# GpSimd makes all 128 gathers of a head, SyncE and ScalarE fetch no rows, and a unit's gathers signal on two semaphores

## The chip, the cores and the metric

The kernel runs on one core of one Trainium2 chip. The metric is the time of one execution on the device in microseconds; 10164.97 us is the median of three executions of the kernel before. The profile is of a further execution, with its own time. Engines are named as in the profile: PE is TensorE's matmul and PEld its weight load, DVE is VectorE, ACT ScalarE, POOL GpSimd, SP SyncE; a q behind a name (SPq, ACTq) marks what the engine's sequencer issues.

## The reference, cut to what matters

A graph attention layer over 8 batches of 1024 tokens with 128 features is followed by an attention whose keys and values come out of a large table. For each token and each of 8 heads, 16 rows of the table are chosen by their scores, and the weighted sums of these rows are the token's key and value:

```python
    x = x + _L0_gnn_ref(_layernorm(x), adj, L0_gnn_W, L0_gnn_a)
    # then, on the layernorm of x:
        q = (x @ Wq).reshape(b, n, HEADS, DIM) * DIM ** (-0.5)
        kv_scores, indices = _pk(x, Wq_pk, pk_keys)        # the 16 best of 128 * 128, per token and head
        ind = indices + offsets[None, None, :, None]
        k = jnp.einsum('bnhk,bnhkd->bnhd', kv_scores, keys_table[ind])
        v = jnp.einsum('bnhk,bnhkd->bnhd', kv_scores, values_table[ind])
        sim = jnp.where(causal, jnp.einsum('bihd,bjhd->bhij', q, k), neg)
        out = jnp.einsum('bhij,bjhd->bhid', jax.nn.softmax(sim), v)
    x = x + out_reshaped @ Wo
```

The table has 8 x 16384 rows. Key and value of a row stand side by side, 256 floats or 1 KB. The whole computation looks up 8 x 1024 x 8 x 16 = 1,048,576 rows.

## The kernel before, in words

A unit is one tile of 128 tokens for one head: 8 batches x 8 heads x 8 tiles make 512 units. In the code n counts heads over all batches (0 to 63) and t is the tile (0 to 7); unit u is n * 8 + t. The five engines run their own programs, and semaphores with running counts order them.

For a unit, VectorE chooses 16 table rows for each token (choose_sets, choose_sums, choose_rows) and leaves their numbers in idx; this is done one head ahead, so that the choice for head n + 1 is interleaved with the sums for head n. GpSimd then makes the gathers (line 345): one indirect DMA fetches the k-th row of all 128 tokens into ring[:, t % 4, k, :]. The ring has four slots; before the gathers of a unit GpSimd waits for idx_ready of that unit and for rows_summed of the unit four back (lines 358 and 359).

The weighted sum of the 16 rows is divided. Rows 0 to 7 go to TensorE (weigh, line 654): eight products with diagonal matrices that ScalarE makes of the weights (line 435). Rows 8 to 15 go to VectorE (add_row, lines 915 and 918), which then adds TensorE's part (sum_rows, line 929) and signals rows_summed. Behind it come the turn of the keys, the scores, the softmax and the two products of the attention (lines 666 to 713), and VectorE adds the head's result to acc (line 1058). One row of the graph layer for the next batch is worked on in each head (graph_edges and the others; its edge steps stand at lines 847 and 860).

Three of the eight units of a head, t = 0, 3 and 7 (SETS), have a sixteenth row that GpSimd does not gather, from head 1 on. VectorE writes the byte address of that row of each token to far_at (line 1002). SyncE (t = 3 and 7: far_begin, far_fetch) or ScalarE (t = 0: near_begin, near_fetch) turns the 128 addresses into one line by a small DMA, loads them into registers and issues 128 DMAs of 1 KB, one a token (lines 292 and 481), into the tile far. VectorE waits for far_dma before it uses it. So GpSimd makes 128 gathers in head 0 and 125 in each of the other 63. SyncE also loads x for a later batch and stores the results, between its fetches.

All gathers of a unit signal on one semaphore, rows_dma[t]. TensorE and VectorE both wait until all of them have landed (lines 647 and 1079).

Head 0 is made differently: a first loop over the tiles (lines 1027 to 1042) has the graph rows of batch 0, the choice for head 0 and the sums of its units 0 to 5; its units 6 and 7 are summed in the loop that follows.

Of the kernel before, what the change touches and what calls it, by code (L numbers as in the profile page):

```python
# [5 lines left out]
ALU = mybir.AluOpType  # L6
# [5 lines left out]
U8 = mybir.dt.uint8  # L12
# [11 lines left out]
KV_BYTES = 4 * KV  # L24
# [8 lines left out]
FAR = (3, 7)  # L33
NEAR = 0
NEAR_ROWS = (0, 20, 20, 20, 20, 16, 16, 16)
SETS = FAR + (NEAR,)
FAR_ROW = TOPK - 1
LOADED = 32
# [8 lines left out]
def gat_and_product_key_attention(nc, x, adj, W, WT, a, WqpkT, keysT, Wq, table, Wo, out):  # L47
    with ExitStack() as ctx:
# [64 lines left out]
        far = sb("far", [P, len(SETS), KV])  # L113
        far_at = sb("far_at", [P, len(SETS)], U32)
        far_row = sb("far_row", [1, len(SETS), P], U32)
# [34 lines left out]
        rows_dma = [sem(f"rows_dma{t}") for t in range(UNITS)]  # L150
        far_row_dma = [sem(f"far_row_dma{t}") for t in SETS]
        far_dma = [sem(f"far_dma{t}") for t in SETS]
# [62 lines left out]

        table_bytes = table.bitcast(U8).rearrange("r d -> (r d)")

        def gathered(n, t):

            return n * (TOPK - (t in SETS)) * 16 + TOPK * 16  # L220

# [22 lines left out]
        @block.sync  # L244
        def _(sp):
            sp.dma_start(xin[:], x[0].rearrange("(t p) d -> p t d", p=P)).then_inc(x_dma, 16)
            sp.dma_start(w_t[:], WT).then_inc(w_dma, 16)
            sp.dma_start(a_sb[:], a).then_inc(w_dma, 16)
            sp.dma_start(w_ext[:, 0:P], W).then_inc(w_dma, 16)
            sp.dma_start(mask[:].bitcast(I32), adj.rearrange("(t p) n -> p t n", p=P)).then_inc(adj_dma, 16)  # L250
            sp.dma_start(wpk_t, WqpkT).then_inc(in_dma, 16)
            sp.dma_start(keys_t, keysT).then_inc(in_dma, 16)
            sp.dma_start(wq[:], Wq.rearrange("p (h n) -> p h n", h=HEADS)).then_inc(in_dma, 16)
            sp.dma_start(wo[:], Wo.rearrange("(h p) n -> p h n", p=P)).then_inc(in_dma, 16)

            def stores(b):
                for t in range(TILES):

                    sp.wait_ge(y_added, b * HEADS * UNITS + (HEADS - 1) * UNITS + t + 1)
                    sp.sem_inc(sp_mark, 1)  # L260
                    src = acc[:, bass.ds(b % 2, 1), t * P:(t + 1) * P].rearrange("p o n -> p (o n)")
                    dst_ = out[bass.ds(b, 1), t * P:(t + 1) * P, :].rearrange("o p n -> (o p) n")
                    sp.dma_start(dst_, src).then_inc(out_dma, 16)

            def load(b):

                sp.wait_ge(g_xn, b * TILES)
                sp.sem_inc(sp_mark, 1)
                sp.dma_start(xin[:], x[bass.ds(b, 1)].rearrange("o (t p) d -> (o p) t d", p=P)) \
                    .then_inc(x_dma, 16)  # L270

            def far_begin(n, i):

                sp.wait_ge(idx_ready, n * UNITS + SETS[i] + 1)
                sp.sem_inc(sp_mark, 1)
                with nc.allow_non_contiguous_dma(reason="one table address of each token"):
                    sp.dma_start(far_row[0:1, i, :], far_at[:, i:i + 1]).then_inc(far_row_dma[i], 16)

            def far_fetch(n, i):

                sp.wait_ge(far_row_dma[i], n * 16)
                sp.sem_inc(sp_mark, 1)
                if not (isinstance(n, int) and n == 1):
                    sp.wait_ge(rows_summed, (n - 1) * UNITS + SETS[i] + 1)
                    sp.sem_inc(sp_mark, 1)
                for q in range(0, P, LOADED):
                    _, at = nc.values_load_multi_w_load_instructions(
                        far_row[0:1, i, q:q + LOADED], engines=[mybir.EngineType.SP],
                        min_val=0, max_val=(HEADS * NUM_KV - 1) * KV_BYTES,
                        skip_runtime_bounds_check_because="made of two positions below 128 and a head below 8")  # L290
                    for j in range(LOADED):
                        sp.dma_start(far[q + j:q + j + 1, i, :].bitcast(U8), table_bytes[bass.ds(at[j], KV_BYTES)]) \
                            .then_inc(far_dma[i], 16)

            last_set = len(FAR) - 1

            def far_sets(n, sets, final=False):
                for i in sets:
                    if i < last_set:
                        far_begin(n, i + 1)  # L300
                    elif not final:
                        far_begin(n + 1, 0)
                    far_fetch(n, i)

            def turn(b):
                far_sets((b + 1) * HEADS, range(0, last_set))
                stores(b)
                far_sets((b + 1) * HEADS, range(last_set, last_set + 1))

            load(1)  # L310
            far_begin(1, last_set + 1)
            far_begin(1, 0)
            far_fetch(1, last_set + 1)
            with sp.Fori(1, HEADS) as h:
                far_sets(h, range(len(FAR)))
            with sp.Fori(0, BATCH - 2) as b:
                load(b + 2)
                turn(b)
                with sp.Fori(1, HEADS) as h:
                    far_sets((b + 1) * HEADS + h, range(len(FAR)))  # L320
            turn(BATCH - 2)
            with sp.Fori(1, HEADS - 1) as h:
                far_sets((BATCH - 1) * HEADS + h, range(len(FAR)))
            far_sets(BATCH * HEADS - 1, range(len(FAR)), True)
            stores(BATCH - 1)
            sp.wait_ge(out_dma, BATCH * TILES * 16)
# [3 lines left out]
        def _(pool):  # L330
# [12 lines left out]
            def gathers(t, first=False):  # L343
                for k in range(TOPK if first or t not in SETS else FAR_ROW):
                    pool.indirect_dma_start(  # L345
                        out=ring[:, t % RING, k, :], out_offset=None, in_=table,
                        in_offset=bass.IndirectOffsetOnAxis(ap=idx[:, t, k:k + 1], axis=0)).then_inc(rows_dma[t], 16)

            for t in range(UNITS):
# [5 lines left out]
                gathers(t, True)  # L355
# [9 lines left out]
        def _(act):  # L365
# [93 lines left out]
            near = len(FAR)  # L459

            def near_begin(n):

                act.wait_ge(idx_ready, n * UNITS + NEAR + 1)
                act.sem_inc(act_mark, 1)
                with nc.allow_non_contiguous_dma(reason="one table address of each token"):
                    act.dma_start(far_row[0:1, near, :], far_at[:, near:near + 1]).then_inc(far_row_dma[near], 16)

            def near_fetch(n, part):

                if NEAR_ROWS[part - 1] == 0:  # L470
                    act.wait_ge(far_row_dma[near], n * 16)
                    act.sem_inc(act_mark, 1)
                    act.wait_ge(rows_summed, (n - 1) * UNITS + NEAR + 1)
                    act.sem_inc(act_mark, 1)
                q = sum(NEAR_ROWS[:part])
                _, at = nc.values_load_multi_w_load_instructions(
                    far_row[0:1, near, q:q + NEAR_ROWS[part]], engines=[mybir.EngineType.Activation],
                    min_val=0, max_val=(HEADS * NUM_KV - 1) * KV_BYTES,
                    skip_runtime_bounds_check_because="made of two positions below 128 and a head below 8")
                for j in range(NEAR_ROWS[part]):  # L480
                    act.dma_start(far[q + j:q + j + 1, near, :].bitcast(U8), table_bytes[bass.ds(at[j], KV_BYTES)]) \  # L481
                        .then_inc(far_dma[near], 16)

# [29 lines left out]
            def head(b, h, n, graph, ahead, first=False):  # L513
                if ahead and not first:
                    query_weights((h + 1) % HEADS, n + 1)
                for t in range(UNITS):
# [10 lines left out]
                    if ahead and t == 1 and not first:  # L527
                        near_begin(n + 1)
# [22 lines left out]
                    if ahead and t >= 1 and not first:  # L551
                        near_fetch(n + 1, t)
# [20 lines left out]
        def _(pe):  # L573
# [70 lines left out]
            def weigh(n, t, graph):  # L644

                u = n * UNITS + t
                pe.wait_ge(rows_dma[t], gathered(n, t))
# [154 lines left out]
        def _(dve):  # L802
# [103 lines left out]
            def add_row(n, t, k):  # L906
# [3 lines left out]
                if k == FAR_ROW and t in SETS and not (isinstance(n, int) and n == 0):  # L910
                    rows = far[:, SETS.index(t), :]
                    dve.wait_ge(far_dma[SETS.index(t)], P * 16)
                    dve.sem_clear(far_dma[SETS.index(t)])
# [78 lines left out]
            def choose_rows(t, a_unit, c):  # L992
# [7 lines left out]
                if t in SETS:  # L1000
                    i = SETS.index(t)
                    step(nc.vector.tensor_scalar(far_at[:, i:i + 1], idxf[:, FAR_ROW:FAR_ROW + 1], float(KV_BYTES), None,
                                                 ALU.mult))
# [23 lines left out]
            for it in range(TILES):  # L1027
# [6 lines left out]
                if it >= LEAD:  # L1034

                    dve.wait_ge(rows_dma[it - LEAD], TOPK * 16)
# [24 lines left out]
            def head(b, h, n, graph, ahead, first=False):  # L1061
                for t in range(UNITS):
# [16 lines left out]
                    dve.wait_ge(rows_dma[t], gathered(n, t))  # L1079
# [70 lines left out]
```

## Time and profile before

| | us |
|---|---|
| median of three executions | 10164.97 (10164.08 to 10166.6) |
| the profiled execution, its own time | 10142.43 |
| its span, from the first to the last instruction | 10140.6 |
| GpSimd busy | 7606.1 |
| VectorE busy | 6964.0 |
| TensorE busy, products | 5529.0 |
| ScalarE busy | 2996.0 |

The page of the profile has the busy time of each engine, the DMA queues, the chain of work that ended last and the costliest groups of instructions. The trace behind it answers for one line, one stretch or one engine in order of time. A group's row gives busy time, mean ns of one, and the idle time of the engine just ahead of it with what ended it; "issue" means that nothing in the profile did.

### The profile page before, as it was taken

What the parts mean: (1) busy time and instruction counts of PE and PEld (TensorE: products, weight loads), DVE (VectorE), ACT (ScalarE), POOL (GpSimd) and SP (SyncE); (2) the same over time, 40 slices, a digit from 0 to 9 for tenths busy, and PEclk for the clock granted to TensorE, in tenths of its full rate; (3) what the DMA queues carried; (4) which work ended last, traced back from release to release, by engine and by line L of the source; (5) the groups of instructions that cost most, each with busy time, mean ns of one, the idle gap of its engine ahead of it and who ended that gap; (6) DMA issues with size and microseconds to landing.
All of it is one profiled execution on the core that took longest, in us unless ns stands there. A gap on an engine that the chain in (4) does not pass through costs nothing.

```text
span 10140.6 us, 173604 instructions
## 1 busy us (share of the span) xinstructions
PE 5529.0 (55%) x23108; PEld 4323.6 (43%) x23108; DVE 6964.0 (69%) x42780; ACT 2996.0 (30%) x9770; POOL 7606.1 (75%) x8020
## 2 busy tenths in 40 slices
PE   5655555555555555555555555555555555555555
PEld 4544444444444444444444444444444444434343
DVE  8866667666766667666776666766667676666663
ACT  4322232222322223222232232322323222222222
POOL 5777777777777777777777777777777777777776
PEclk6777777777777777777777777777777777777777
DMA  3333333333333333333333333333333333333333
GB/s 109 103 108 108 108 112 108 108 108 108 112 108 108 108 108 112 108 108 108 108 112 108 108 108 108 112 108 108 108 110 110 108 108 108 108 110 108 108 108 100
DMA packets 481297, 1099.25 MB, mean 108 GB/s; under 512 B 180864, under 2 KB 222720, under 8 KB 479968
## 3 DMA queue, kind: packets, MB, share of 16 engines
q0 software_dynamic: 384144, 1049.48, 35.8%
q1 hardware_dynamic: 71152, 31.60, 1.2%
q10 hardware_dynamic: 24800, 8.19, 0.4%
q14 instruction: 1184, 9.70, 0.3%
q8 instruction: 17, 0.28, 0.0%
HBM read 1084.36 MB, written 4.19 MB: 107 GB/s over the span
## 4 chain that ended last, share of the span: by engine, by line
POOL 73%; issue 24%; DVE 1%; PE 1%; POOLq 0%; DMA 0%; ACT 0%; ACTq 0%; SPq 0%; DVEq 0%
POOL ring L345 73%; PE ps_w L654 0%; DVE hot L996 0%; DMA wo<-in_Wo 0%; POOLq L360 0%; PE ps_o L707 0%; PE ps_p L593 0%; POOLq L358 0%; PE ps_p L597 0%; DMA ring<-in_table,idx 0%; ACTq L481 0%; DVE ps_v L918 0%; PE ps_s L679 0%; PE ps_s L731 0%; PE ps_p L584 0%
## 5 line engine op out<-in xcount | busy, mean ns | idle before, releaser
L345 POOL DMA_INDIRECT ring<-in_table,idx x8003 | 7604.5, 950 | 2508.6 <-issue 2438.0
L654 PE MATMUL ps_w<-ring,diag 128*128 128x256 f32 x8192 | 2975.1, 542 | 3795.3 <-DMA ring<-in_table,idx 3795.3
L654 PEld LDWEIGHTS ps_w<-ring,diag 128*128 128x128 f32 x8192 | 2290.4, 287 | 4378.9 <-issue 3795.1
L996 DVE SCALAR_TENSOR_TENSOR hot<-rank,posf,cand 128x54 f32<-128x54 f32 x8192 | 1661.2, 270 | 0.3
L918 DVE SCALAR_TENSOR_TENSOR ps_v<-ring,wgt,ps_v 128x256 f32<-128x256 f32 x3072 | 1475.0, 480 | 19.7
L915 DVE TENSOR_SCALAR ps_v<-ring,wgt 128x256 f32<-128x256 f32 x512 | 248.5, 485 | 1760.3 <-DMA ring<-in_table,idx 1760.1
L435 ACT ACTIVATE diag<-ident,wgt 128x128 f32<-128x128 f32 x4096 | 1253.6, 395 | 2.2 <-PE ps_w L654 2.2
L444 ACT ACTIVATE prob<-ps_s,nmax 128x128 f32<-128x128 f32 (+7 forms) x512 | 377.7, 738 | 2253.7 <-issue 1718.1
L452 ACT COPY probT<-ps_p 128x512 f32<-128x512 f32 (+3 forms) x768 | 342.5, 480 | 2209.7 <-PE ps_p L698 2209.6
L929 DVE TENSOR_TENSOR kv<-part,ps_w 128x256 f32<-128x256 f32 x512 | 215.5, 421 | 869.7 <-PE ps_w L654 527.7
L707 PE MATMUL ps_o<-probT,kv 128*128 128x128 f32 x4608 | 642.2, 286 | 52.6 <-ACT probT L452 49.1
L707 PEld LDWEIGHTS ps_o<-probT,kv 128*128 128x128 f32 x4608 | 587.7, 196 | 155.6 <-ACT probT L452 128.4
L996 DVE DVE_READ_ACCUMULATOR hot<-rank,posf,cand 128x1 f32 x8192 | 649.0, 79 | 0.0
L679 PE MATMUL ps_s<-kT,qT 128*128 128x512 f32 (+3 forms) x1536 | 595.8, 497 | 1.7 <-issue 1.2
L698 PE MATMUL ps_p<-ident,prob 128*128 128x128 f32 x2304 | 346.6, 278 | 163.1 <-ACT prob L444 162.6
L939 DVE MAX8 side<-ps_v 128x8 f32<-128x128 f32 x1024 | 253.1, 288 | 216.7 <-issue 185.8
L1047 DVE TENSOR_REDUCE nmax<-ps_s 128x1 f32<-128x128 f32 (+7 forms) x512 | 382.3, 747 | 0.0
L698 PEld LDWEIGHTS ps_p<-ident,prob 128*128 128x128 f32 x2304 | 281.7, 143 | 221.9 <-issue 90.5
L632 PE MATMUL ps_v<-pk,xt 128*128 (+1 forms) x1026 | 359.6, 434 | 22.3 <-ACT xt L410 18.6
L713 PE MATMUL ps_o<-wo,oT 128*128 (+1 forms) x1024 | 237.3, 315 | 186.5 <-ACT oT L456 186.1
L679 PEld LDWEIGHTS ps_s<-kT,qT 128*128 128x128 f32 x1536 | 264.9, 197 | 129.7 <-issue 125.6
L666 PE MATMUL ps_t<-ident,kv 128*128 128x128 f32 x512 | 165.7, 324 | 235.4 <-DVE kv L929 226.6
(119 smaller groups left out, 7196.7 us busy)
## 6 DMA issues: line engine op xcount, KB each, us to landing
far<-in_table SPq DMA_DIRECT2D x16256, 1.0 KB
ring<-in_table,idx POOLq DMA_INDIRECT x8003
far<-in_table ACTq DMA_DIRECT2D x7936, 1.0 KB
xin<-in_x SPq DMA_DIRECT2D x8, 512.0 KB
mask<-in_adj SPq DMA_DIRECT2D x1, 4096.0 KB, 14.2
out_x<-acc SPq DMA_DIRECT2D x64, 64.0 KB
far_row<-far_at SPq DMA_DIRECT2D x127, 0.5 KB, 2.8
far_row<-far_at ACTq DMA_DIRECT2D x62, 0.5 KB
```

Source lines behind the costliest of these rows:

```text
L345: pool.indirect_dma_start(out=ring[:, t % RING, k, :], out_offset=None, in_=table, in_offset=bass.IndirectOffsetOnAxis(ap=idx[:, t, k:k + ...
L435: nc.scalar.mul(diag[:, k, :], ident[:], wgt[:, t, k:k + 1]).then_inc(diag_ready, 1)
L444: nc.scalar.activation(prob[:, 0:cols], ps_s[:, 0:cols], ACT.Exp, bias=nmax[:, 0:1], accum_out=psum_row[:, 0:1]).then_inc(p_exp, 1)
L452: nc.scalar.copy(probT[:, c * 512:c * 512 + m], ps_p[:, c, 0:m]).then_inc(p_copied, 1)
L632: nc.tensor.matmul(ps_sim, xt[:, t % 2, :], pk[:, bass.ds(h, 1), :, :].rearrange("p o s n -> p (o s n)"), start=True, stop=True).then_inc( ...
L654: ins = nc.tensor.matmul(pw_ps, diag[:, k, :], ring[:, t % RING, k, :], start=(k == 0), stop=(k == PE_ROWS - 1))
L679: nc.tensor.matmul(ps_s[:, c * 512:c * 512 + m], q, kT[:, c * 512:c * 512 + m], start=True, stop=(c < HALVES[t] - 1))
L698: ins = nc.tensor.transpose(ps_p[:, c, (j % 4) * P:(j % 4 + 1) * P], prob[:, j * P:(j + 1) * P], ident[:])
L707: ins = nc.tensor.matmul(oT_ps, kv[:, j, P:KV], probT[:, j * P:(j + 1) * P], start=(j == 0), stop=(j == t))
L918: row_sum[0] = step(nc.vector.scalar_tensor_tensor(out=part[:] if k == TOPK - 1 else ps_part, in0=rows, scalar=w, in1=ps_part, op0=ALU.mul ...
L996: c = step(nc.vector.scalar_tensor_tensor(out=hot[:, k, :], in0=rank[:], scalar=posf[:, k:k + 1], in1=cand[:, 1, :], op0=ALU.is_equal, op1 ...
L1047: nc.vector.tensor_reduce(nmax[:], ps_s[:, 0:(t + 1) * P], AX_X, ALU.max, negate=True) \
```

## The change

GpSimd makes 16 gathers in every unit. The tiles far, far_at and far_row, the fetches of SyncE and ScalarE with their semaphores, and VectorE's step that writes far_at go. SyncE loads x and stores results alone. The gathers of a unit signal on two semaphores, the first eight on pe_rows_dma[t] and the last eight on dve_rows_dma[t]; TensorE waits for the first and VectorE for the second.

```diff
-FAR = (3, 7)
-NEAR = 0
-NEAR_ROWS = (0, 20, 20, 20, 20, 16, 16, 16)
-SETS = FAR + (NEAR,)
...
-        rows_dma = [sem(f"rows_dma{t}") for t in range(UNITS)]
-        far_row_dma = [sem(f"far_row_dma{t}") for t in SETS]
-        far_dma = [sem(f"far_dma{t}") for t in SETS]
+        pe_rows_dma = [sem(f"pe_rows_dma{t}") for t in range(UNITS)]
+        dve_rows_dma = [sem(f"dve_rows_dma{t}") for t in range(UNITS)]
...
             load(1)
-            far_begin(1, last_set + 1)
...
-            far_sets(BATCH * HEADS - 1, range(len(FAR)), True)
+            with sp.Fori(2, BATCH) as b:
+                load(b)
+                stores(b - 2)
+            stores(BATCH - 2)
             stores(BATCH - 1)
...
-            def gathers(t, first=False):
-                for k in range(TOPK if first or t not in SETS else FAR_ROW):
+            def gathers(t):
+                for k in range(TOPK):
                     pool.indirect_dma_start(
                         out=ring[:, t % RING, k, :], out_offset=None, in_=table,
-                        in_offset=bass.IndirectOffsetOnAxis(ap=idx[:, t, k:k + 1], axis=0)).then_inc(rows_dma[t], 16)
+                        in_offset=bass.IndirectOffsetOnAxis(ap=idx[:, t, k:k + 1], axis=0)) \
+                        .then_inc(pe_rows_dma[t] if k < PE_ROWS else dve_rows_dma[t], 16)
...
-                    if ahead and t == 1 and not first:
-                        near_begin(n + 1)
...
-                    if ahead and t >= 1 and not first:
-                        near_fetch(n + 1, t)
...
-                pe.wait_ge(rows_dma[t], gathered(n, t))
+                pe.wait_ge(pe_rows_dma[t], (n + 1) * PE_ROWS * 16)
...
-                if k == FAR_ROW and t in SETS and not (isinstance(n, int) and n == 0):
-                    rows = far[:, SETS.index(t), :]
-                    dve.wait_ge(far_dma[SETS.index(t)], P * 16)
-                    dve.sem_clear(far_dma[SETS.index(t)])
...
-                if t in SETS:
-                    i = SETS.index(t)
-                    step(nc.vector.tensor_scalar(far_at[:, i:i + 1], idxf[:, FAR_ROW:FAR_ROW + 1], float(KV_BYTES), None,
-                                                 ALU.mult))
...
-                    dve.wait_ge(rows_dma[it - LEAD], TOPK * 16)
+                    dve.wait_ge(dve_rows_dma[it - LEAD], (TOPK - PE_ROWS) * 16)
...
-                    dve.wait_ge(rows_dma[t], gathered(n, t))
+                    dve.wait_ge(dve_rows_dma[t], (n + 1) * (TOPK - PE_ROWS) * 16)
```

## Rows read from the trace of the kernel before

**Rows 1.** The page: busy time, share of the span and instructions of each engine.

```profile
PE 5529.0 (55%) x23108; PEld 4323.6 (43%) x23108; DVE 6964.0 (69%) x42780; ACT 2996.0 (30%) x9770; POOL 7606.1 (75%) x8020
```

**Rows 2.** The page: the chain that ended last, share of the span by engine, by line.

```profile
POOL 73%; issue 24%; DVE 1%; PE 1%; POOLq 0%; DMA 0%; ACT 0%; ACTq 0%; SPq 0%; DVEq 0%
POOL ring L345 73%; PE ps_w L654 0%; DVE hot L996 0%; DMA wo<-in_Wo 0%; POOLq L360 0%; PE ps_o L707 0%; PE ps_p L593 0%; POOLq L358 0%; PE ps_p L597 0%; DMA ring<-in_table,idx 0%; ACTq L481 0%; DVE ps_v L918 0%; PE ps_s L679 0%; PE ps_s L731 0%; PE ps_p L584 0%
```

**Rows 3.** Groups on GpSimd: count, busy us, mean ns, idle before by releaser.

```profile
L345 POOL DMA_INDIRECT ring<-in_table,idx x8003 | 7604.5, 950 | 2508.6 <-issue 2438.0 <-DVE idx L1004 56.1 <-DVE kv L929 14.4
```

**Rows 4.** View of line 345: durations in ns; idle us and number of pauses.

```profile
L345 POOL DMA_INDIRECT ring<-in_table,idx x8003: 942/946/1235, 58.0 to 10114.4; - x196
...
  issue: 2438.0, 7997
```

**Rows 5.** Line 345 by stretch: length, busy us (gathers), clock, DMA share, GB/s.

```profile
62.00:186.00 124.00, 94.45 (x98) 0.68 0.38 108
5000.00:7500.00 2500.00, 1892.55 (x1993) 0.76 0.38 109
7500.00:10114.00 2614.00, 1978.49 (x2086) 0.75 0.38 109
```

**Rows 6.** In order of time, heads 0 and 1: start, length, idle before.

```profile
181.77 6.46 PE L654 MATMUL ps_w<-ring,diag 128*128 128x256 f32 x16 [3.44 <-DMA ring<-in_table,idx]
...
188.27 0.42 DVE L929 TENSOR_TENSOR kv<-part,ps_w 128x256 f32<-128x256 f32 x1 [1.69 <-PE ps_w L654]
...
258.21 0.95 POOL L345 DMA_INDIRECT ring<-in_table,idx  x1 [0.30 <-issue]
272.69 0.97 POOL L345 DMA_INDIRECT ring<-in_table,idx  x1 [13.53 <-DVE kv L929]
```

**Rows 7.** In order of time, the end of the program.

```profile
10114.41 0.95 POOL L345 DMA_INDIRECT ring<-in_table,idx  x1 [0.30 <-issue]
...
10122.40 0.42 DVE L929 TENSOR_TENSOR kv<-part,ps_w 128x256 f32<-128x256 f32 x1 [1.05 <-PE ps_w L654]
...
10123.94 1.80 PE L707 MATMUL ps_o<-probT,kv 128*128 128x128 f32 x14 [0.71 <-ACT probT L452]
...
10133.52 3.75 PE L707 MATMUL ps_o<-probT,kv 128*128 128x128 f32 x16 [0.77 <-ACT probT L452]
```

**Rows 8.** In order of time, a longer gather and VectorE beside it.

```profile
5147.89 1.67 DVE L847 SCALAR_TENSOR_TENSOR edge<-dst,wh,mask 128x256 f32<-128x256 f32 x4 [0.21 <-issue]
...
5148.40 1.18 POOL L345 DMA_INDIRECT ring<-in_table,idx  x1 [0.31 <-issue]
```

**Rows 9.** Groups on VectorE: the last row of a unit, out of far.

```profile
L918 DVE SCALAR_TENSOR_TENSOR part<-far,wgt,ps_v 128x256 f32<-128x256 f32 x189 | 90.8, 481 | 9.5 <-DMA far<-in_table 9.4
```

**Rows 10.** SyncE's queue in order of time: one fetch.

```profile
5033.38 48.34 SPq L292 DMA_DIRECT2D far<-in_table  x128
```

**Rows 11.** GpSimd in order of time, beside that fetch and after it.

```profile
5035.66 0.95 POOL L345 DMA_INDIRECT ring<-in_table,idx  x1 [0.30 <-issue]
...
5079.51 0.94 POOL L345 DMA_INDIRECT ring<-in_table,idx  x1 [0.30 <-issue]
...
5085.76 0.95 POOL L345 DMA_INDIRECT ring<-in_table,idx  x1 [0.30 <-issue]
...
5109.54 0.99 POOL L345 DMA_INDIRECT ring<-in_table,idx  x1 [0.30 <-issue]
```

**Rows 12.** View of line 292, SyncE's fetches: issue times in ns, first and last.

```profile
L292 SPq DMA_DIRECT2D far<-in_table x16256: 224/225/508, 243.8 to 10073.4; - x199
```

**Rows 13.** The last 7 us by engine, then granted clock, DMA share, GB/s.

```profile
10132.00:10139.00 7.00, 4.99 (x22) 4.14 (x20) 0.35 (x1) 1.37 (x3) 0.00 (x0) 0.63 0.00 0
```

**Rows 14.** In order of time: a unit's sum, and the gather that needs its slot.

```profile
6400.14 0.42 DVE L929 TENSOR_TENSOR kv<-part,ps_w 128x256 f32<-128x256 f32 x1 [8.70 <-PE ps_o L707]
...
6432.29 0.94 POOL L345 DMA_INDIRECT ring<-in_table,idx  x1 [0.30 <-issue]
```

**Rows 15.** The page: DMA queues, packets, MB, share of 16 engines.

```profile
q0 software_dynamic: 384144, 1049.48, 35.8%
q1 hardware_dynamic: 71152, 31.60, 1.2%
```

More of the change, by code:

```diff
@@ L11 @@
 U32 = mybir.dt.uint32
-U8 = mybir.dt.uint8
 AX_X = mybir.AxisListType.X
@@ L23 @@
 KV = 2 * P
-KV_BYTES = 4 * KV
 RING = 4
@@ L32 @@
 SUMMED = UNITS - LEAD
-FAR = (3, 7)
-NEAR = 0
-NEAR_ROWS = (0, 20, 20, 20, 20, 16, 16, 16)
-SETS = FAR + (NEAR,)
-FAR_ROW = TOPK - 1
-LOADED = 32
 BIG = 1e30
@@ L112, in gat_and_product_key_attention @@
         ring = sb("ring", [P, RING, TOPK, KV])
-        far = sb("far", [P, len(SETS), KV])
-        far_at = sb("far_at", [P, len(SETS)], U32)
-        far_row = sb("far_row", [1, len(SETS), P], U32)
         part = sb("part", [P, KV])
@@ L214, in gat_and_product_key_attention @@
         dve_mark = sem("dve_mark")
-        table_bytes = table.bitcast(U8).rearrange("r d -> (r d)")
-        def gathered(n, t):
-            return n * (TOPK - (t in SETS)) * 16 + TOPK * 16
         HALVES = [1 + (t >= 4) for t in range(TILES)]
@@ L270, in load @@
                     .then_inc(x_dma, 16)
[L272 to L308, printed above, removed]
@@ L310, in _ @@
-            load(1)
-            far_begin(1, last_set + 1)
[L312 to L323, printed above, removed]
@@ L354, in _ @@
                     pool.wait_ge(rows_summed, t - RING + 1)
-                gathers(t, True)
+                gathers(t)
             with pool.Fori(1, BATCH * HEADS) as n:
@@ L456, in attend_out @@
                 nc.scalar.copy(oT[:], oT_ps).then_inc(o_copied, 1)
[L459 to L482, printed above, removed]
             act.wait_ge(aux_mm, 1)
```

## The prediction

> **What bounds the kernel now.** I read the busy times first. GpSimd is the busiest engine: 7606.1 us, 75% of the span, while VectorE has 69% and TensorE 55% [rows 1]. Busy time alone does not decide, so the chain of work that ended last comes next: 73% of it is line 345 on GpSimd and 24% is "issue" [rows 2]. Together that is one engine from the first gather to the last. The group of line 345 says what the 24% is: 8003 gathers of 950 ns, and before them 2508.6 us idle, of which 2438.0 us are released by nothing, 56.1 us by VectorE's indices (the start of the program) and 14.4 us by its sums, that is by a free ring slot [rows 3]; 13.53 us of these are one wait [rows 6]. The view of that line has the count: 7997 pauses of 2438.0/7997 = 0.305 us [rows 4]. So GpSimd never waits for another engine but at the start; a gather costs 0.946 us (its median) plus the pause of 0.305 us, 1.251 us in all, and the end comes when the last gather is made.
>
> The stretches confirm it: 1993 gathers in 2500 us and 2086 in 2614 us, 1.254 and 1.253 us each [rows 5]. More exactly: from the gather at 272.69 us (the 160th: 128 of head 0, 15 and 16 of units 0 and 1 of head 1 lie ahead of it) to the last at 10114.41 us there are 7843 steps in 9841.72 us, 1.2548 us each [rows 6, 7].
>
> The surplus of 0.004 us over 1.251 is not spread over all gathers. A gather at 5148.40 us takes 1.18 us beside VectorE's edge step of line 847 [rows 8]; such steps come once a head. 125 x 0.0038 = 0.48 us of surplus a head.
>
> **Part 1: 189 gathers more.** VectorE takes 189 rows from the tile far [rows 9], three in each of 63 heads; each was fetched by 128 small DMAs on SyncE or ScalarE and becomes one gather of GpSimd. One of the 189 (unit 0 of head 1) comes ahead of the 13.53 us wait and only shortens it: GpSimd made its last gather before it at 258.21 us and went on at 272.69 us [rows 6]. If that cover were gone it would cost its 1.25 us too. The other 188 lie on the path. I price them at 1.251 us, not at 1.2548, since the surplus belongs to VectorE's steps, which stay one a head: 188 x 1.251 = **+235.2 us** (by the mean it would be 235.9; by the shortest gather, 0.942 + 0.305, 234.4).
>
> **Part 2: the fetches go.** SyncE loses two fetches of 128 rows a head (one took 48.34 us of its queue [rows 10]), ScalarE one, VectorE the step that makes far_at, and both queues the small DMAs of the addresses. None of the three is on the chain, except VectorE at the start (part 3). What is queued behind the fetches on SyncE, the load of x and the stores, can only come earlier, and their readers run behind GpSimd. VectorE's wait for far goes and becomes a part of the wait for its eight gathers. VectorE has 6964.0/512 = 13.6 us of work in a unit [rows 1] and GpSimd needs 16 x 1.251 = 20.0 us, so it goes on waiting for rows.
>
> The open question is whether the fetches slow the gathers down, since then their absence pays something back. During one fetch of 128 rows, from 5035.66 to 5079.51 us, 35 steps take 43.85 us, 1.2529 us each; from 5085.76 to 5109.54 us, with SyncE quiet, 19 steps take 23.78 us, 1.2516 us each [rows 10, 11]. The difference of 1.3 ns would be 8032 x 0.0013 = 10 us. On the other side, between 62 and 186 us no row is fetched on SyncE, whose first is issued at 243.8 us [rows 12], and there 98 gathers take 124 us, 1.265 us each [rows 5]: slower, with an edge step in each unit rather than in each head. I take nothing, by the rows of the same kind of head, and keep the whole surplus as a bound: if the new beat of 128 gathers to VectorE's steps lets it vanish, 63 x 0.48 = -30 us; if it doubles, +30 us.
>
> **Part 3: two semaphores.** TensorE now starts a unit's eight products when the first eight gathers have landed, some 8 x 1.25 = 10 us before VectorE may start on the second eight. In between nothing of this reaches the end, since both engines wait for GpSimd. It counts twice. At the start VectorE's sum of unit 5 came 1.69 us late because of TensorE's products, which took 6.46 us from 181.77 us [rows 6]; with the products done earlier this sum, and VectorE's queue behind it up to the release at 272.69 us, come 1.7 us earlier: **-1.7 us** (between 0 and -2). At the end the last sum waited 1.05 us in the same way [rows 7]; that goes. But the products of that unit then lie before a pause, and TensorE works through the rest after it: its 14 products took 1.80 us, 129 ns each, while the 16 of the last unit took 3.75 us, 234 ns each [rows 7], at a granted clock of 0.63, between the two levels [rows 13]. Should the first come at the slow rate, 14 x 0.105 = 1.5 us are lost, and the scores behind it could lose as much. I take 0 out of -1 to +3 us.
>
> Does a second semaphore cost GpSimd anything? There are 512 changes more. The trace has such changes now, at each unit: the first gather of a unit at 6432.29 us follows a pause of 0.30 us like any other [rows 14]. Nothing; 5 us if each were 0.01 us.
>
> **The sum.** 235.2 - 1.7 + 0 = +233.5 us. Against the profiled execution, 10142.43 us (span 10140.6 us), that is 10375.9 us. The runs shown have a median of 10164.97 us, 22.5 us over the profiled one; the forecast stands against them: 10164.97 + 233.5 = **10398 us**, 2.3% slower.
>
> **The rivals.**
> *Not slower: the fetches hold up the gathers.* Place: each gather on GpSimd, while 189 x 128 = 24192 small DMAs share the DMA engines with it. Price: each ns that a gather gains is 8.0 us. Point: with 8031 steps instead of 7843 in the same time and 1.7 us more, a step must fall to 9843.4/8031 = 1.2257 us, 29 ns under the mean now and 21 ns under the shortest gather with its pause. At 44 ns, the excess of the gather at 5109.54 us over a common one [rows 11], it would give 10398 - 353 = 10045 us. Against it: the two stretches above differ by 1.3 ns. Chance 2%.
>
> *No change: the shared DMA engines are the bound.* If the engines that carry the rows set the pace, a row costs the same whichever queue brings it, and the time stays at 10165 less 1.7, 10163 us. What speaks for it: all rows run over the same 16 engines. Against it: the packets of GpSimd's queue take 35.8% of their time and SyncE's queue 1.2% [rows 15], and the gathers run back to back without a release from any DMA [rows 4]. The Trainium skill (DMA: Bandwidth & Descriptors, "Issuing engines are not separate DMA queues") says just this: that issuing from several engines saves only the sequencer's issue time, usually small beside the transfer. By that rule this change would cost next to nothing; in this trace the issue is the larger of the two. Chance 3%.
>
> *Slower still: a new wait on the ring.* GpSimd must find a slot summed four units back. The tightest place in steady state is at a batch's first head: the sum at 6400.14 us ends 31.7 us ahead of the gather at 6432.29 us that needs it [rows 14]. If VectorE fell behind there as at the start, seven such turns of 13.5 us would give 10398 + 95 = 10493 us. Against it: with more gathers in the units between, this room grows by up to 2.5 us. Chance 4%.
>
> *A pace outside the bounds* on the slower side, for a reason that the trace doesn't show, above 10431 us: 5%. My forecast has the remaining 86%.
>
> **How the numbers follow.** The range is the forecast with the surplus of the pace gone or doubled, -30 or +30 us, and the tail's bounds, -1 and +3: 10367 to 10431 us. About 0.2% is what a measurement of this kernel can tell from no change. Slower by more: 0.86 + 0.04 + 0.05 = 0.95; within: 0.03; faster: 0.02.
>
> **What would show it.** Right: line 345 has 8192 gathers at about 0.950 us with pauses of 0.305 us, GpSimd's single long wait is near 10.6 us instead of 13.53 us, a head takes 128 x 1.251 + 0.5 = 160.6 us, and TensorE's eight products no longer end in the last sum's wait. Wrong: a mean gather below 0.93 us (the first rival), pauses ended by DMAs (the second), or waits for kv outside the first head (the third).

## The result, and the profile after

The changed kernel takes 10386.82 us (median of 8 runs, 10385.5 to 10388.64) beside 10164.94 us of the kernel before (8 runs): the ratio is 1.0218, with a 95% interval of 1.0207 to 1.023. That is 221.9 us more; the forecast was 233.5 us more, 10398 us, with a range from 10367 to 10431. Its profiled execution took 10367.78 us, with a span of 10366.0 us.

The page of the changed kernel: busy times, the chain by engine, GpSimd's group, and the two larger DMA queues. They answer to [rows 1], [rows 2], [rows 3] and [rows 15].

```profile
PE 5478.2 (53%) x23108; PEld 4450.5 (43%) x23108; DVE 6966.1 (67%) x42588; ACT 3136.0 (30%) x9770; POOL 7777.4 (75%) x8209
...
POOL 74%; issue 24%; DVE 1%; PE 0%; POOLq 0%; DMA 0%; ACT 0%; SPq 0%; DVEq 0%; ACTq 0%
...
L279 POOL DMA_INDIRECT ring<-in_table,idx x8192 | 7775.9, 949 | 2561.7 <-issue 2494.8
...
q0 software_dynamic: 393216, 1074.27, 35.8%
q1 hardware_dynamic: 20352, 14.82, 0.5%
```

The chain is as it was, GpSimd from end to end. There are 8192 gathers (line 279 is line 345 of before), at 949 ns and 2494.8/8190 = 0.305 us of pause. SyncE's queue is nearly empty. The view of that line (durations in ns, then who ended GpSimd's idle time, us and times) answers to [rows 4]:

```profile
L279 POOL DMA_INDIRECT ring<-in_table,idx x8192: 942/946/1221, 58.3 to 10338.9; - x200
...
  issue: 2494.8, 8190
  DVE idx L902: 56.0, 1
  DVE kv L831: 10.9, 1
```

GpSimd waits twice, for the first indices and once for a slot. The same line in two stretches (length, busy us and gathers, clock, DMA share, GB/s) answers to [rows 5]:

```profile
5000.00:7500.00 2500.00, 1892.68 (x1994) 0.72 0.37 106
7500.00:10114.00 2614.00, 1978.30 (x2087) 0.72 0.36 106
```

Both stretches hold one gather more than before, 1994 for 1993 and 2087 for 2086. Last, the two places where the second semaphore was to count, in order of time; they answer to [rows 6] and [rows 7]:

```profile
177.30 5.23 PE L560 MATMUL ps_w<-ring,diag 128*128 128x256 f32 x16
186.88 0.42 DVE L831 TENSOR_TENSOR kv<-part,ps_w 128x256 f32<-128x256 f32 x1
...
259.65 0.94 POOL L279 DMA_INDIRECT ring<-in_table,idx  x1 [0.30 <-issue]
271.44 0.98 POOL L279 DMA_INDIRECT ring<-in_table,idx  x1 [10.85 <-DVE kv L831]
...
10332.44 3.62 PE L560 MATMUL ps_w<-ring,diag 128*128 128x256 f32 x16
10338.86 0.95 POOL L279 DMA_INDIRECT ring<-in_table,idx  x1 [0.30 <-issue]
10345.89 0.42 DVE L831 TENSOR_TENSOR kv<-part,ps_w 128x256 f32<-128x256 f32 x1
10346.64 3.19 PE L613 MATMUL ps_o<-probT,kv 128*128 128x128 f32 x14
10358.88 3.75 PE L613 MATMUL ps_o<-probT,kv 128*128 128x128 f32 x16 [0.77 <-ACT probT L387]
```

With these rows the 225.4 us between the two spans come apart. GpSimd is released at 271.44 us instead of 272.69: -1.25 us. From there to the last gather stand 8031 steps in 10067.42 us instead of 7843 in 9841.72 us: +225.7 us. That is 188 steps of 1.2548 us, +235.9 us, less 1.27 ns on each of 8031 steps, -10.2 us. And the way from the last gather to the end is 0.9 us longer.

### The profile page after: what moved, and what is told of

The parts are those of the page before. It is cut to its first block, busy times and chain, and to the rows that moved or that the text cites. A ratio compares the mean times of both kernels' runs of the same rounds, so it can differ in the third digit from the quotient of the medians.

```text
span 10366.0 us, 122720 instructions
## 1 busy us (share of the span) xinstructions
PE 5478.2 (53%) x23108; PEld 4450.5 (43%) x23108; DVE 6966.1 (67%) x42588; ACT 3136.0 (30%) x9770; POOL 7777.4 (75%) x8209
## 4 chain that ended last, share of the span: by engine, by line
POOL 74%; issue 24%; DVE 1%; PE 0%; POOLq 0%; DMA 0%; ACT 0%; SPq 0%; DVEq 0%; ACTq 0%
POOL ring L279 74%; DVE hot L898 0%; DMA wo<-in_Wo 0%; POOLq L295 0%; POOLq L293 0%; PE ps_o L613 0%; DVE ps_v L820 0%; PE ps_s L637 0%; DVE nmax L945 0%; POOLq L294 0%; DMA ring<-in_table,idx 0%; PE ps_s L585 0%; POOLq L291 0%; PE ps_p L499 0%; DVE cand L872 0%
## 5 line engine op out<-in xcount | busy, mean ns | idle before, releaser
L279 POOL DMA_INDIRECT ring<-in_table,idx x8192 | 7775.9, 949 | 2561.7 <-issue 2494.8
L572 PE MATMUL ps_t<-ident,kv 128*128 128x128 f32 x512 | 238.4, 466 | 4221.9 <-DVE kv L831 4221.9
L560 PE MATMUL ps_w<-ring,diag 128*128 128x256 f32 x8192 | 2050.4, 408 | 77.0 <-DMA ring<-in_table,idx 76.9
L560 PEld LDWEIGHTS ps_w<-ring,diag 128*128 128x128 f32 x8192 | 1653.1, 207 | 351.8 <-issue 104.9
L355 ACT ACTIVATE ew<-top,ntop 128x16 f32<-128x16 f32 x512 | 157.5, 308 | 3289.0 <-DVE ntop L886 3288.9
L613 PEld LDWEIGHTS ps_o<-probT,kv 128*128 128x128 f32 x4608 | 1018.3, 311 | 139.2 <-ACT probT L387 60.6
L613 PE MATMUL ps_o<-probT,kv 128*128 128x128 f32 x4608 | 1008.4, 396 | 46.1 <-ACT probT L387 46.1
L585 PE MATMUL ps_s<-kT,qT 128*128 128x512 f32 (+3 forms) x1536 | 788.7, 634 | 1.0 <-issue 0.7
L538 PE MATMUL ps_v<-pk,xt 128*128 (+1 forms) x1026 | 559.0, 646 | 12.3 <-ACT xt L345 7.4
L585 PEld LDWEIGHTS ps_s<-kT,qT 128*128 128x128 f32 x1536 | 368.9, 272 | 195.5 <-issue 186.6
L374 ACT COPY kT<-ps_t 128x128 f32<-128x128 f32 x512 | 135.6, 265 | 950.4 <-PE ps_t L572 950.4
## 6 DMA issues: line engine op xcount, KB each, us to landing
ring<-in_WqpkT SPq DMA_DIRECT2D x1, 512.0 KB, 16.6
```

The costliest lines, as they stand in the source:

```text
L279: pool.indirect_dma_start(out=ring[:, t % RING, k, :], out_offset=None, in_=table, in_offset=bass.IndirectOffsetOnAxis(ap=idx[:, t, k:k + ...
L538: nc.tensor.matmul(ps_sim, xt[:, t % 2, :], pk[:, bass.ds(h, 1), :, :].rearrange("p o s n -> p (o s n)"), start=True, stop=True).then_inc( ...
L560: ins = nc.tensor.matmul(pw_ps, diag[:, k, :], ring[:, t % RING, k, :], start=(k == 0), stop=(k == PE_ROWS - 1))
L572: nc.tensor.transpose(ps_t[:, 0, :], kv[:, t, 0:P], ident[:]).then_inc(k_tp, 1)
L585: nc.tensor.matmul(ps_s[:, c * 512:c * 512 + m], q, kT[:, c * 512:c * 512 + m], start=True, stop=(c < HALVES[t] - 1))
L613: ins = nc.tensor.matmul(oT_ps, kv[:, j, P:KV], probT[:, j * P:(j + 1) * P], start=(j == 0), stop=(j == t))
```

## The experiments

All were timed beside the kernel before, in three groups with a chip each: the first four kernels of the table, the next four, the last three. The kernel before took 10141.0, 10141.3 and 10148.8 us there. So differences and ratios within a group are compared. On the chip of the result the kernel before took 10164.9 us, and the times that the first four expectations name are on that scale; the ratio of the changed kernel was about the same everywhere, while its difference to the kernel before moved between 221.4 and 225.7 us.

| kernel | gathers of a head | fetched rows a head | us | kernel before, same group | difference |
|---|---|---|---|---|---|
| two_sems | 125 | 3 | 10139.2 | 10141.0 | -1.8 |
| one_sem | 128 | 0 | 10368.2 | 10141.0 | +227.2 |
| fetch_unused | 128 | 3, unused | 10372.4 | 10141.0 | +231.4 |
| rows_left_out | 125 | 0 | 10129.6 | 10141.0 | -11.4 |
| after_again (the changed kernel) | 128 | 0 | 10367.0 | 10141.3 | +225.7 |
| sp_three | 124 | 4 | 10230.9 | 10141.3 | +89.6 |
| half_rows | 128, half as wide | 0 | 10361.8 | 10141.3 | +220.5 |
| edges_twice | 128 | 0 | 10374.6 | 10141.3 | +233.3 |
| sp_three_shared | 124 | 4 | 10072.7 | 10148.8 | -76.1 |
| fetch_unused_2 (as fetch_unused) | 128 | 3, unused | 10379.7 | 10148.8 | +230.9 |
| after_third (the changed kernel) | 128 | 0 | 10370.2 | 10148.8 | +221.4 |

**The second semaphore alone.** The kernel before, with the semaphores of the changed one:

```diff
-                        in_offset=bass.IndirectOffsetOnAxis(ap=idx[:, t, k:k + 1], axis=0)).then_inc(rows_dma[t], 16)
+                        in_offset=bass.IndirectOffsetOnAxis(ap=idx[:, t, k:k + 1], axis=0)) \
+                        .then_inc(pe_rows_dma[t] if k < PE_ROWS else dve_rows_dma[t], 16)
...
-                pe.wait_ge(rows_dma[t], gathered(n, t))
+                pe.wait_ge(pe_rows_dma[t], (n + 1) * PE_ROWS * 16)
```

> The kernel before with the second semaphore alone: GpSimd still makes 125 gathers a head, SyncE and ScalarE still fetch. Theory (the issue of gathers on GpSimd sets the end, the semaphores only move work that waits for it): 10163 to 10166 us, GpSimd's steps stay at 1.2548 us, its one wait is 1 to 2 us shorter. Rival A (the 1.3 ns that a step lost in the changed kernel come from the second semaphore, since TensorE's products no longer run beside VectorE's sums): steps of 1.2535 us and 10155 us.

Measured: 10139.2 us, 1.8 us under the kernel before, with a ratio of 0.9998 (0.9989 to 1.0007), so no change at all lies within the interval. Rival A, which wanted 10 us less than the kernel before, falls. GpSimd's wait at the start was 11.33 us instead of 13.53 us, and it ended at 270.99 us instead of 272.69. The profiled execution of this kernel took 10154.2 us, 15 us above its other runs, so its steps are not compared with others.

**One semaphore in the changed kernel.** The same edit backwards.

> The changed kernel with one semaphore a unit again: all 128 gathers on GpSimd, no fetches. Theory: 10387 to 10390 us, steps of 1.2536 us; GpSimd's wait at the start and the last sum's wait for TensorE's products come back (about 2 us). Rival A (the semaphore made the steps shorter): steps of 1.2548 us and 10397 us.

Measured: 227.2 us over the kernel before, against 225.7 us for the changed kernel in the second group. By itself this stands between the theory (222 to 225 us over the kernel before) and rival A (232 us); beside 225.7 us it is nearer the theory. The start did not come back as expected: in this profile GpSimd is released at 270.88 us, earlier than the 271.44 us of the changed kernel. So by the medians the second semaphore is worth some 2 us, and that is not told from nothing.

**The fetches kept, their rows unused.** The kernel two_sems with all gathers, and VectorE reading the ring:

```diff
-                for k in range(TOPK if first or t not in SETS else FAR_ROW):
+                for k in range(TOPK):
...
-                    rows = far[:, SETS.index(t), :]
```

> Two semaphores, GpSimd makes all 128 gathers, and SyncE and ScalarE still fetch their three rows a head into far, where VectorE waits for them and clears the semaphore but uses GpSimd's row. Theory B (the fetches cost each gather 1.3 ns): steps of 1.2548 us, 10397 us. Rival C (the 1.3 ns are the beat of 128 against 125 gathers with VectorE's steps, and the fetches cost nothing): steps of 1.2536 us, 10387 us. If the fetches weighed as much as the gathers they replace, the time would lie far above both.

Measured: 10372.4 us, 231.4 us over the kernel before, where theory B says 232 and rival C 222, and 4.2 us over one_sem of the same group. Against the changed kernel of the second group (+225.7) it is 5.7 us, between theory B's 10 and rival C's nothing. So I ran it again beside the changed kernel:

> The kernel with all gathers on GpSimd and the fetches kept unused once more, beside the changed kernel on the same chip. If the fetches slow the gathers: 4 to 10 us over the changed kernel; if the 5 us between the two were the chips: equal within 1 us.

> The changed kernel on the chip of the two above: 225 to 226 us over the kernel before, as it was.

Measured: 10379.7 us (10372.6 to 10381.9) against 10370.2 us (10369.5 to 10371.6), 9.5 us. The changed kernel came out 221.4 us over the kernel before, below the 225 to 226 expected. The runs of the pair don't overlap, nor do those of fetch_unused and one_sem; the intervals of their ratios to the kernel before, some 0.13% on either side, do, so the size is known to a few us at best.

**Neither gathered nor fetched.** The changed kernel without the sixteenth row of units 0, 3 and 7; VectorE adds what the slot still holds:

```diff
-                for k in range(TOPK):
+                for k in range(TOPK if first or t not in (0, 3, 7) else TOPK - 1):
```

> The changed kernel with the sixteenth row of units 0, 3 and 7 neither gathered nor fetched from head 1 on; VectorE uses what the ring slot still holds, so that part of the computation is left out. 125 gathers a head as before, without any fetch. Theory B (the fetches cost 1.3 ns a gather): steps of 1.2536 us, 10154 us. Rival C (beat of 125 gathers): steps of 1.2548 us, 10164 us. Both say that three gathers a head are worth the 222 us between the two kernels, within 10 us.

Measured: 10129.6 us (10126.6 to 10133.4), 9.6 us under two_sems, which has the same 125 gathers and the fetches. Theory B said -10 against the kernel before, where -11.4 was measured. So the kernels with fetches are 5.7, 9.5 and 9.6 us slower than those without (the first number compares two groups), 0.7 to 1.2 ns for each gather; rival C, with nothing, falls. And three gathers a head alone are worth 10367.0 - 10141.3 + 11.4 = 237.1 us, 188 x 1.261. That is outside the 222 us, 10 us more or less, that the expectation gave them: in the 222 us the absence of the fetches is already taken off.

**The changed kernel as a base.**

> The changed kernel once more, beside the next three on one chip, as their base. By the runs so far (one semaphore 227 us over the kernel before, fetches kept but unused 231 us over it): 225 to 226 us over the kernel before if the fetches of that kernel cost 5 us in all (theory B: up to 10 us), 231 us if they cost nothing (rival C).

Measured: +225.7 us. Its profile has steps of 1.2537 us; that of after_third 1.2544, that of the result 1.2536. One kernel's steps differ by 0.8 ns from profile to profile, so a difference of 1 ns between two profiles alone, as in the section above, shows nothing: the price of the fetches rests on the medians.

**Where the longer gathers stand.** The traces say more than the mean step. I sorted the gathers behind the long wait by what VectorE does beside them: those that touch its choice of rows (line 996 before, 32 instructions in 3.2 us of every unit), of the rest those that touch an edge step (lines 847 and 860), and all others. The others take 945.8 ns in the kernel before and in the changed one. In the kernel before it is 945.8 ns for the 4230 of them that run while rows of SyncE are under way (from its issue to 2.5 us behind it), and 945.6 ns for the other 1789. So a fetch does not lengthen the gathers that it runs beside. What changes is the gathers beside the choice of rows, and with them the moment at which that choice begins:

| kernel | fetches | semaphores | gathers beside the choice: number, mean ns, over 0.97 us | choices that begin 0.50 to 0.75 us after a gather's start, of 497 |
|---|---|---|---|---|
| before | yes | one | 1666, 955.5, 365 | 118 |
| fetch_unused_2 | yes | two | 1687, 954.6, 336 | 227 |
| one_sem | no | one | 1644, 955.6, 368 | 99 |
| after | no | two | 1661, 951.8, 223 | 465 |
| rows_left_out | no | two | 1650, 951.4, 194 | 446 |

Added up, the gathers beside the choice take 16.3 us more than at 945.8 ns each in the kernel before, and 10.0 us more in the changed one; this and 2.0 us of shorter pauses are most of the 10.2 us by which the steps shrank. One of them is the gather of 0.99 us at 5109.54 us [rows 11]; the last instruction of the choice begins 0.49 us after it:

```profile
5110.03 0.26 DVE L996 SCALAR_TENSOR_TENSOR hot<-rank,posf,cand 128x54 f32<-128x54 f32 x1
```

One_sem has no fetch and as many long gathers there as the kernel before. (It is hardly slower than the changed kernel all the same, since its gathers beside edge steps take 11.7 us more than the others, and those of the changed kernel 15.2 us more.) So the fetches seem to cost what they do by moving VectorE's choice of rows against the gathers, not by running beside them. No run moved the choice alone, so this is read from the traces and not shown by an experiment.

**Half as wide.** The changed kernel with 512 B a row (the same numbers now count half rows, so other rows are read):

```diff
+            half_rows = table.rearrange("r (a d) -> (r a) d", a=2)
...
-                        out=ring[:, t % RING, k, :], out_offset=None, in_=table,
+                        out=ring[:, t % RING, k, 0:P], out_offset=None, in_=half_rows,
```

> The changed kernel with gathers of 128 floats instead of 256, the right halves of the ring being zero: half of each row's computation is left out. Theory (a gather costs GpSimd its issue, whatever it carries): the time of the changed kernel within 10 us, steps of 1.25 us. Rival (the shared DMA engines set the pace): steps shorten with the bytes, down to half, and the time falls by hundreds of us.

Measured: 10361.8 us, 5.2 us (0.05%) under the changed kernel. In its view of the gathers' line the median is 944 ns instead of 946:

```profile
L283 POOL DMA_INDIRECT ring<-in_table,idx x8192: 940/944/1228, 58.5 to 10334.9; - x200
```

Next one stretch of it, with the busy us (and instructions) of TensorE's products, its weight loads, VectorE, ScalarE and GpSimd, then clock, DMA share and GB/s; and behind it the same stretch of after_third, the changed kernel:

```profile
5000.00:7500.00 2500.00, 1321.42 (x5611) 1079.12 (x5611) 1693.62 (x10357) 766.85 (x2379) 1892.34 (x1995) 0.74 0.21 54
```

```profile
5000.00:7500.00 2500.00, 1333.33 (x5630) 1083.61 (x5628) 1691.11 (x10339) 767.96 (x2376) 1893.06 (x1993) 0.73 0.37 106
```

The bytes a second go from 106 to 54 GB/s and the DMA engines' share from 0.37 to 0.21, and GpSimd makes 1995 gathers in the stretch instead of 1993. So the shared engines do not set the pace here.

**The edge step twice.** The changed kernel with VectorE's line 847 made twice in each head:

```diff
+                for q in range(0, N, EDGE):
+                    c = step(nc.vector.scalar_tensor_tensor(
+                        out=edge[:, q:q + EDGE], in0=dst[:, q:q + EDGE], scalar=src, in1=m[:, q:q + EDGE],
+                        op0=ALU.add, op1=ALU.add))
+                after(c)
```

> The changed kernel with VectorE's first edge step (line 847 of the kernel before) made twice, with the same result: 1.7 us more of VectorE's work a head, none of it on GpSimd's path. Theory (the surplus of a step over 1.251 us comes from gathers beside certain VectorE steps, a fixed number a head): gathers longer than 1.1 us go from 59 to 90 to 120, and the time rises by 7 to 14 us. Rival: GpSimd doesn't feel it, and the time is that of the changed kernel within 2 us.

Measured: 10374.6 us, 7.6 us over the changed kernel, which is what the theory said, but not for its reason. Of the gathers behind the long wait, 17 are longer than 1.1 us, not 90 to 120 (59 in the changed kernel of the result, 55 in after_again). The time came at the start, where VectorE is on the path and makes the edge step for nine rows of the graph before it releases GpSimd, 9 x 1.67 = 15.0 us more at most:

```profile
262.85 0.95 POOL L279 DMA_INDIRECT ring<-in_table,idx  x1 [0.30 <-issue]
283.47 0.98 POOL L279 DMA_INDIRECT ring<-in_table,idx  x1 [19.68 <-DVE kv L836]
```

GpSimd is released 13.0 us later than in after_again (270.43 us there). From there on the steps are 1.2531 us instead of 1.2537, which gives 4.7 us back and lies within what one kernel's steps vary by; the end is 1.2 us shorter. The sum is 7.1 us, the difference of the two spans. So the theory that the surplus of a step is tied to the number of edge steps falls. Place still counts: all 17 touch an edge step, as do the 59, and the 57 of the kernel before.

**One fetch more on SyncE.** If a row on GpSimd costs its gather, one row less should pay. The kernel two_sems with another list:

```diff
-FAR = (3, 7)
+FAR = (1, 4, 7)
```

> The kernel before with two semaphores and one fetch more on SyncE: FAR is t = 1, 4 and 7 instead of 3 and 7, so GpSimd makes 124 gathers a head. Theory: the same step the other way: 63 gathers less at 1.2548 us are -79 us, the further fetches cost 3 us, in all 75 us less than the kernel before with two semaphores, about 0.9925 of the kernel before. Rival D (SyncE can't keep up): three fetches of 48.3 us and what lies between them need some 150 of the 154.5 us that a head would take; if they need more, VectorE waits for far, the chain of waits goes through SyncE, and the time is at or above the kernel before.

Measured: 10230.9 us, 0.9% slower than the kernel before, with 63 gathers fewer: rival D. The page has this chain:

```profile
SPq 78%; issue 20%; POOL 1%; DVE 0%; PE 0%; DMA 0%; ACT 0%; DVEq 0%; POOLq 0%
```

It has left GpSimd for SyncE's queue. VectorE's longest wait (us, times, longest) is the one for the fetched row:

```profile
DVE part L920 <- DMA far<-in_table: 1842.4, 212, 22.8
```

And SyncE's queue in order of time (start, length):

```profile
5009.19 48.37 SPq L293 DMA_DIRECT2D far<-in_table  x128
5057.76 0.49 SPq L278 DMA_DIRECT2D far_row<-far_at  x1
5060.70 48.32 SPq L293 DMA_DIRECT2D far<-in_table  x128
5109.23 0.49 SPq L278 DMA_DIRECT2D far_row<-far_at  x1
5112.22 48.15 SPq L293 DMA_DIRECT2D far<-in_table  x128
```

From fetch to fetch SyncE needs 5060.70 - 5009.19 = 51.5 us, three times that is 154.5, and GpSimd's 124 gathers need 155.6: there is nothing left for a wait, a load or a store, and every late fetch keeps VectorE, which keeps a ring slot.

**The third fetch shared with ScalarE.** ScalarE fetches 32 of the 128 tokens of unit 4's row, 16 in each of its steps 6 and 7, and SyncE 96:

```diff
+            def shared_fetch(n, part):
+                half = LOADED // 2
...
+                q = P - LOADED + half * (part - 6)
...
+                for j in range(half):
+                    act.dma_start(far[q + j:q + j + 1, SHARED, :].bitcast(U8), table_bytes[bass.ds(at[j], KV_BYTES)]) \
+                        .then_inc(far_dma[SHARED], 16)
...
+                    if ahead and t >= 6 and not first:
+                        shared_fetch(n + 1, t)
```

> As the kernel with three fetches of SyncE, but of the row of unit 4 ScalarE fetches the last 32 tokens, 16 in each of its last two steps of a head. SyncE then issues 352 DMAs a head instead of 384: 3 x 51.5 - 32 x 0.378 = 142 us against GpSimd's 124 x 1.2548 = 155.6 us. Theory (whoever has the longest issue a head sets the time): the chain returns to GpSimd, 75 to 79 us less than the kernel before with two semaphores, 0.9925 of the kernel before, 10062 to 10068 us where that takes 10141. Rival (it was not SyncE's issue that held the three fetches up, but the wait for far in VectorE's order or ScalarE's added 10 us a head): the time stays above the kernel before.

Measured: 10072.7 us, a ratio of 0.9925 (0.9912 to 0.9939) to the kernel before, and 297.5 us under the changed kernel of the same group. Its chain, from the page:

```profile
POOL 68%; issue 24%; SPq 3%; PE 2%; ACTq 1%; DVE 1%; POOLq 0%; DMA 0%; ACT 0%; DVEq 0%
```

And its group of gathers, with the idle us before them by releaser:

```profile
L348 POOL DMA_INDIRECT ring<-in_table,idx x7940 | 7544.3, 950 | 2493.9 <-issue 2421.1 <-DVE idx L1026 59.0 <-DVE kv L951 13.8
```

GpSimd is the chain again, its idle time beside the pauses is that of the start, and 63 gathers fewer, with the second semaphore, are 76 us less than the kernel before. The expectation, 75 to 79 us under two_sems, comes to some 77 to 81 us under the kernel before. This version is faster than both kernels.

## Why the prediction was right, point by point

**The bound: shown.** GpSimd's issue of gathers set the end before and after. Adding three gathers a head cost 221 to 237 us, taking one away gave 76 us, and halving what a gather carries gave 5 us.

**188 gathers at 1.251 us: right.** The forecast said +235.2 us; the experiment that adds the gathers without touching the fetches (fetch_unused against two_sems) has 10372.4 - 10139.2 = 233.2 us. The gather hidden in the wait at the start is confirmed by the count: 160 gathers lie ahead of the wait instead of 159.

**The fetches' absence at nothing: the term that was mis-sized.** I saw 1.3 ns between two stretches, worked out 10 us from it, and took none, since the stretch at the start spoke against it. The runs have 5.7 to 9.6 us. This is most of what lies between the forecast's 233.5 us and the 221.4 to 225.7 us measured. Neither stretch could tell: over the whole run a gather away from VectorE's two steps takes 945.8 ns with a fetch under way and 945.6 ns without, so that the 10 us of the two stretches came near the runs was luck. The prediction looked for the price in the gathers beside a fetch; the traces have it in the gathers beside VectorE's choice of rows, in kernels whose choice begins at any moment of a gather. That the fetches cost time is shown by the medians; this way is read from the traces.

**The surplus of a step: right as a bound, half right as a reason.** I tied 0.48 us a head to VectorE's edge steps by one row [rows 8]. All 57 gathers over 1.1 us do touch an edge step, but gathers beside the edge steps hold 16.6 us of the surplus and gathers beside the choice of rows, which the prediction does not name, another 16.3 us. And it is no fixed price of a step: doubling the edge step left fewer long gathers, not more. What in these steps makes a gather 0.99 or 1.2 us long stays open; the bound of -30 to +30 us that I made of it was wider than all that was found.

**The second semaphore: the waits as said, the size not told from nothing.** VectorE's sum at 186.88 us has no wait, since TensorE's products began at 177.30 us, and the start came 1.25 us earlier (1.7 forecast). But the release lies at 270.43 to 271.59 us in three profiles of the changed kernel, at 272.48 us in rows_left_out, with two semaphores as well, and at 270.88 us with one. The end lost 0.9 us, within the bounds of -1 to +3 and for the reason given: the 14 products after the pause took 3.19 us instead of 1.80 us. It too differs from profile to profile, 24.5 to 27.1 us from the last gather on in the changed kernel against 26.2 us before. On its own the semaphore was worth 1.8 us, inside the noise.

**The rivals.** *No change, by the shared DMA engines*, falls twice, by the result and by half_rows. The rule of the Trainium skill that stood behind it (DMA: Bandwidth & Descriptors, "Issuing engines are not separate DMA queues") has the small term and the large one the other way round for such rows (it says "usually", and this is another case): here the issue, 1.25 us a gather, is all of the price, and half of the bytes are worth 0.05%. *Not slower, by fetches that hold up the gathers*, has at most a trace of its effect, 0.7 to 1.2 ns a gather, and not the 29 ns from which it would have decided. *A new wait on the ring* did not come: GpSimd waited for a sum once, 10.85 us, against the 10.6 us that the prediction worked out.

## What to carry to other kernels

Where one engine issues the whole time, a step moved to it costs its duration and pause, to 1% here (233.2 us beside 235.2), and what the step carries hardly matters. A queue that takes work off such an engine pays until its own issue for one round of the loop reaches the round's time: count it with all that stands between its DMAs (51.5 us a fetch, not 48.4), and split it before that point. And when an experiment gives the number that a theory wants, look in its trace for the theory's cause as well: edges_twice had the number and not the cause. When a step changes by a nanosecond, sort its instructions by what runs beside them before blaming what was taken away.

## What the runs showed of the hardware

A gather of 128 rows with half of the bytes took 944 ns instead of 946 at the median. In the kernel before, gathers beside VectorE's edge steps took 1051 ns in the mean, those beside its choice of rows 955.5 ns, all others 945.8 ns, and those of them beside VectorE's adding of rows (line 918) 946.0 ns. SyncE needed 51.5 us for 128 rows one by one, some 41 times what GpSimd needs for them in one gather, and was still worth using.

TensorE's work moved without a gain. Two groups of the page of the kernel before, and the same two of the changed kernel (busy us, mean ns, idle us before):

```profile
L654 PE MATMUL ps_w<-ring,diag 128*128 128x256 f32 x8192 | 2975.1, 542 | 3795.3 <-DMA ring<-in_table,idx 3795.3
...
L707 PE MATMUL ps_o<-probT,kv 128*128 128x128 f32 x4608 | 642.2, 286 | 52.6 <-ACT probT L452 49.1
```

```profile
L560 PE MATMUL ps_w<-ring,diag 128*128 128x256 f32 x8192 | 2050.4, 408 | 77.0 <-DMA ring<-in_table,idx 76.9
...
L613 PE MATMUL ps_o<-probT,kv 128*128 128x128 f32 x4608 | 1008.4, 396 | 46.1 <-ACT probT L387 46.1
```

The eight products of a unit no longer stand behind a long wait and got shorter; the products with kv now come sooner behind one, TensorE's wait for VectorE's sum (4221.9 us in all before line 572, 226.6 us before the same line 666 of the kernel before), and got longer. The mean granted clock went from 0.752 to 0.731, and beyond the last unit none of it reached the end.
